# Two of four batches' experts on 15 tiles of sorted (token, expert) pairs, the other two dense in plain float32

## The chip, the cores and the metric

One program runs on all 8 cores of a Trainium2 chip. Each core computes 4 of the 32 sequences on its own; nothing is exchanged. The metric is the device time in microseconds of the slowest core. The program is written engine by engine: TensorE (PE), VectorE (DVE), ScalarE (ACT), GpSimd (POOL) and SyncE (SP, which here only issues DMAs) each work through a list in the order in which the code emits it, and meet at semaphores.

## The reference

```python
x = x + attention(layernorm(x), ...)   # 256 tokens, d 128, 16 heads of 8, distances clipped to +-64
x = x + experts(layernorm(x), ...)

# experts
gate_logits = x @ gate_kernel                      # 8 experts
top_k_weights, top_k_indices = top_k(gate_logits, 2)
weights = scatter(softmax(top_k_weights))          # zero for the other six
layer_mult = silu(x @ w0[n]) * (x @ w1[n])         # 128 -> 256, all n
output = sum over n of (layer_mult @ wo[n]) * weights[n]
```

Only two of the eight experts of a token enter its sum with a weight that is not zero.

## The kernel before

A core's work is 64 **slots**: 4 batches x 2 halves of the heads (a unit) x 8 query blocks of 32. A slot computes the scores of its block (`scores`, L513 and L522), their row maximum (`max_of`, L961, VectorE), two exponentials (L808, ScalarE), and a store of the probabilities to a scratch in HBM, from which SP loads the diagonal band back (`prel`). One slot later TensorE transposes the probabilities (`transposes`, L534) and ScalarE copies them out (`take_pT`, L816); in half of the slots POOL masks part of them (`mask_far`, L375). Five slots later TensorE transposes the band (`band_transposes`, L547); every fourth slot it forms a context (`context`, L571 to L577). Scores alternate between two pairs of PSUM banks until the experts start, and then have one pair.

Around this, tables place the steps of a batch at half slots: `PRE` (layer norm, projection L455, the stacked and spread queries; POOL's `build_a2`, L361) and `POST` (output projection, second layer norm, gate, top two). The tables are the same for each batch, 16 slots apart, so slots 12 to 27, 28 to 43 and 44 to 59 repeat one pattern, but for what a fifth batch would bring.

The experts are dense: for each of 4 batches all 8 experts for all 256 tokens. A float32 product is made of three matmuls in the fast float32 form: inputs and weights are split into a high and a low part, and the product low x low is left out (`hidden`, L598 to L600; POOL splits the weights once, L383 and L385, VectorE and ScalarE each batch's input). `HALVES` says which half of an expert (gate or linear part) stands in which slot: one half each in slots 28 to 75, two each in slots 76 to 83. After a half, `output` (L612) multiplies an earlier expert by `wo` in plain float32. ScalarE takes tanh (L839), VectorE makes the gated product (L1036, L1042: 128x512) and adds each expert with its weight to the residual (`add_expert`, L1053). From slot 28 the copies `take_rT` and `take_context` are ScalarE's, before that VectorE's. The last slot with scores is 63; in slots 64 to 83 stand 28 halves and the last batch's rest.

## Time and profile before

| | |
|---|---|
| median of 3 runs | 274.96 us (274.69 to 288.97) |
| profiled execution, its own time | 272.51 us |
| its span, slowest core (the cores: 268.0 to 270.7) | 270.7 us |
| TensorE busy | 247.8 us, 92% |
| VectorE / ScalarE / POOL busy | 176.2 / 142.3 / 89.0 us |
| chain that ended last | PE 68%, DMA 11%, DVE 10% |
| HBM read and written | 22.8 MB |

The time of a run holds what lies before the first and behind the last instruction of the span: 1.8 us here. TensorE's busy time counts its matmuls from start to modelled end, so it shows where the engine had work, not how fast it was. The chain of waits is followed from the last instruction back; its shares say which engine the end hung on.

### The profile page before, as it was taken

How to read it: one execution, taken by the hardware profiler on the slowest of the kernel's cores; microseconds unless marked ns; L12 is line 12 of the kernel's file. 1: busy time of each engine (PE TensorE's matmuls, PEld its weight loads, DVE VectorE, ACT ScalarE, POOL GpSimd, SP SyncE). 2: the span in 40 equal slices, each digit the busy share in tenths (PEclk: the TensorE clock that was granted, in tenths of full speed). 3: DMA queues.
4: the chain of work that ended last, by engine and by line, in shares of the span. 5: the costliest groups of instructions: out<-in, count | busy, mean ns of one | idle time of the engine just before them, and what ended most of it. 6: DMA issues, size and time to landing. Idle time of an engine off the chain costs nothing.

```text
span 270.7 us, 8901 instructions; the slowest of 8 cores (268.0 to 270.7 us)
## 1 busy us (share of the span) xinstructions
PE 247.8 (92%) x3470; PEld 209.1 (77%) x3470; DVE 176.2 (65%) x422; ACT 142.3 (53%) x321; POOL 89.0 (33%) x159
## 2 busy tenths in 40 slices
PE   6759979998898898999999999999999999888993
PEld 2337657786677687888998898888988889877993
DVE  4977754575576679447674686365657555379883
ACT  1135654746456475756575757575757572322220
POOL 4506999698022344702123154311111210010000
PEclk9765888999999999999999999999999999999999
DMA  6993543543455454434353444444444442000000
GB/s 120 268 281 107 114 102 74 116 118 71 101 107 118 87 105 80 75 71 91 63 91 59 88 91 96 75 90 90 73 76 88 92 92 41 2 0 4 19 2 19
DMA packets 42473, 23.40 MB, mean 86 GB/s; under 512 B 8512, under 2 KB 41664, under 8 KB 42432
## 3 DMA queue, kind: packets, MB, share of 16 engines
q1 hardware_dynamic: 42432, 22.84, 39.8%
q8 instruction: 28, 0.46, 0.8%
q14 instruction: 13, 0.11, 0.3%
HBM read 13.19 MB, written 9.63 MB: 84 GB/s over the span
## 4 chain that ended last, share of the span: by engine, by line
PE 68%; DMA 11%; DVE 10%; SPq 4%; issue 4%; ACT 2%; DVEq 0%; ACTq 0%
PE o_b L612 11%; PE pt_b L534 7%; PE s_b L522 6%; DMA pscr<-prob 6%; PE h_b L598 5%; PE rt_b L571 5%; PE s_b L513 4%; DMA prel<-pscr 4%; PE h_b L600 4%; PE h_b L599 4%; PE rt_b L547 4%; SPq L309 4%; PE rt_b L574 2%; DVE nmax L961 2%; PE lx_b L465 2%
## 5 line engine op out<-in xcount | busy, mean ns | idle before, releaser
L961 DVE TENSOR_REDUCE nmax<-s_b 128x2 f32<-128x512 f32 x50 | 34.5, 689 | 41.7 <-PE s_b L522 41.6
L808 ACT ACTIVATE prob<-s_b,nmax 128x256 f32<-128x256 f32 x100 | 42.0, 471 | 35.5 <-DVE nmax L961 35.5
L375 POOL TENSOR_TENSOR pm<-pT,tri 128x256 f32<-128x256 f32 x32 | 23.4, 732 | 91.6 <-ACT pT L816 89.7
L816 ACT ACTIVATE pT<-pt_b 128x512 f32<-128x512 f32 x64 | 38.3, 599 | 12.6 <-PE pt_b L534 11.2
L534 PE MATMUL pt_b<-small_sb,prob 128*128 128x128 f32 x256 | 39.8, 280 | 0.0
L612 PE MATMUL o_b<-wo_sb,ffn 128*128 128x128 f32 x256 | 34.2, 276 | 3.5 <-DVE resid L1053 3.4
L361 POOL TENSOR_TENSOR a<-qk,head 128x256 fp32r<-128x256 f32 x56 | 32.6, 614 | 10.1 <-ACT qk L748 10.1
L612 PEld LDWEIGHTS o_b<-wo_sb,ffn 128*128 128x128 f32 x256 | 31.2, 191 | 4.5 <-DVE ffn L1042 3.7
L598 PE MATMUL h_b<-xw_hi,w_hi 128*128 128x256 f32 x100 | 31.8, 318 | 0.0
L534 PEld LDWEIGHTS pt_b<-small_sb,prob 128*128 128x128 f32 x256 | 31.1, 146 | 0.4 <-issue 0.2
L547 PE MATMUL rt_b<-small_sb,prel 128*128 128x128 f32 x128 | 25.2, 279 | 4.2 <-DMA prel<-pscr 3.5
L824 ACT ACTIVATE rT<-rt_b 128x256 f32<-128x256 f32 x41 | 15.7, 384 | 25.2 <-PE rt_b L547 25.2
L513 PE MATMUL s_b<-qk,a 128*128 128x256 f32 x100 | 24.8, 330 | 3.8 <-DVE qk L955 3.4
L600 PE MATMUL h_b<-xw_hi,w_lo 128*128 128x256 f32 x100 | 28.2, 282 | 0.0
L599 PE MATMUL h_b<-xw_lo,w_hi 128*128 128x256 f32 x100 | 28.0, 280 | 0.0
L522 PE MATMUL s_b<-ek,a 64*32 64x72 f32 (+15 forms) x800 | 23.3, 291 | 0.0
L571 PE MATMUL rt_b<-pT,val 128*32 128x128 f32 x512 | 20.4, 275 | 1.8 <-issue 1.0
L839 ACT ACTIVATE ffn<-h_b 128x512 f32<-128x512 f32 x25 | 15.0, 601 | 11.2 <-PE h_b L600 11.2
L547 PEld LDWEIGHTS rt_b<-small_sb,prel 128*128 128x128 f32 x128 | 15.4, 142 | 6.7 <-issue 5.6
L598 PEld LDWEIGHTS h_b<-xw_hi,w_hi 128*128 128x128 f32 x100 | 18.8, 188 | 2.2 <-issue 0.7
L1036 DVE SCALAR_TENSOR_TENSOR ffn<-ffn,h_b 128x512 f32<-128x512 f32 x25 | 17.0, 681 | 5.2 <-ACT ffn L839 5.2
L1053 DVE SCALAR_TENSOR_TENSOR resid<-o_b,wf,resid 128x128 f32<-128x128 f32 x64 | 19.3, 343 | 1.3 <-PE o_b L612 1.3
(157 smaller groups left out, 489.6 us busy)
## 6 DMA issues: line engine op xcount, KB each, us to landing
prel<-pscr SPq DMA_DIRECT2D x128, 64.0 KB, 2.9
pscr<-prob SPq DMA_DIRECT2D x32, 160.0 KB, 3.0
pscr<-prob SPq DMA_DIRECT2D x16, 128.0 KB, 3.1
pscr<-prob SPq DMA_DIRECT2D x16, 96.0 KB, 3.1
prob<-w SPq DMA_DIRECT2D x1, 1024.0 KB, 11.1
ffn<-w SPq DMA_DIRECT2D x1, 1024.0 KB, 13.5
resid<-x SPq DMA_DIRECT2D x4, 128.0 KB, 5.9
out<-resid SPq DMA_DIRECT2D x4, 128.0 KB, 2.5
```

The lines of the kernel that those rows point to most:

```text
L513: mm(o[:, g2, 0:S], a2[:, u % 2, g2, QS * n:QS * n + QS, :].rearrange("p q h -> p (q h)"), qk[:, b % 2, 2 * half + g2, 1, :], start=True, ...
L522: last = mm(o[32 * i:32 * i + 32, g2, k0:k0 + width], a1[rows, u % 2, oct_, :, :].rearrange("p q h -> p (q h)"), ek[rows, c, j0:j0 + width ...
L534: last = tr(PT[:, S * g2 + P * kc:S * g2 + P * kc + P], prob[:, v % 2, n, g2, P * kc:P * kc + P], ident)
L547: last = tr(RT[:, P * g2:P * g2 + P], prel[:, n, g2, :], ident)
L571: mm(o_of(g2, m), val[:, b % 2, kc, UH * half + GH * g2 + m, :], pT[:, k, :, g2, kc, m, :], start=(kc == 0), stop=False)
L598: mm(o_m, w01_hi[:, i, e, cols], xw_hi[:, b % 2, :], start=True, stop=False)
L599: mm(o_m, w01_hi[:, i, e, cols], xw_lo[:, b % 2, :], start=False, stop=False)
L600: last = mm(o_m, w01_lo[:, i, e, cols], xw_hi[:, b % 2, :], start=False, stop=True)
L612: last = mm(OB[:, D * c:D * c + D], act_of[j % RING][:, S * m + P * c:S * m + P * c + P], wo_sb[:, e, m, :], start=(m == 0), stop=(m == NM ...
L808: f(prob[:, u % 2, n, g2, :], logits(slot)[:, g2, 0:S], ACT.Exp, bias=nmax[:, slot % 2, g2:g2 + 1], scale=1.0).then_inc(s_exp, 1)
L816: f(pT[:, hu % 2, hp, :, :, :, :].rearrange("p x c h q -> p (x c) h q"), PT[:, :].rearrange("p (a q h) -> p a h q", a=NG * NC, h=GH), ACT. ...
L961: V.tensor_reduce(nmax[:, slot % 2, :], logits(slot)[:, :, 0:S], AX.X, ALU.max, negate=True).then_inc(s_mx, 1)
```

## The change

Batches 0 and 1 no longer go through all experts. When both have been gated, VectorE turns their 2 x 512 (token, expert) pairs into row numbers of a list sorted by expert, each expert's part filled up to a multiple of 128 rows (`gate_picks`, `running_sums`, `rank` on TensorE, `route`, `route_pairs`, in slots 44 to 47). POOL scatters the normalised rows by eight indirect DMAs into a list of 15 x 128 rows in HBM, which SP filled with zeros at the start; SP loads it back in four parts. Each of the 15 **tiles** has one expert, whose number POOL reads into a register and whose weights it copies to a fixed place. TensorE computes a tile a slot from slot 52 (three in 64 to 66), ScalarE and VectorE gate it at 128x256. The results go to HBM, POOL gathers them back by eight indirect DMAs in slots 68 to 71, and VectorE adds the two rows of each token, weighted, in slot 73.

Batches 2 and 3 stay dense, with all 16 experts in slots 67 to 77 and each product one plain float32 matmul; the splitting is gone. Scores keep both pairs of banks up to slot 51. `take_rT` and `take_context` are VectorE's in all slots.

Left out below are tensors, semaphores and the small arithmetic of the routing: 17 dependent VectorE instructions of 8 to 120 columns (`running_sums` 4, `route` 7, `route_pairs` 6) and `gate_picks`, which stands in place of `gate_weights`. `TILES` maps a slot to tile numbers; `tile_hidden(k)` and `tile_output(k - 1)` stand behind each other in slot 52 + k, ahead of the band's transposes. `scatter`, `gather` and `tile_weights` are POOL's, the four functions from `rank` on TensorE's, then two of ScalarE, two of VectorE.

```diff
+TILED = 2
+TCH = TILED * NC
+NT = (2 * TILED * S + NE * (P - 1)) // P
+NJ = (NB - TILED) * NE
 WIN = R + P
...
+TILE_SLOT = 52
+ROUTE = {"PREFIX": 91, "RANK": 93, "PAIRS": 95}
+SCATTER_SLOT, TILES_IN_SLOT, GATHER_SLOT, ADD_TILES_SLOT = 48, 50, 68, 73
+TILE_ROWS = {102: range(0, 4), 111: range(4, 8), 114: range(8, 12), 120: range(12, NT)}
+TILE_PARTS = (range(0, 4), range(4, 8), range(8, 12), range(12, NT))
+TILES = {**{TILE_SLOT + t_: [t_] for t_ in range(UH * NU - TILE_SLOT)},
+         UH * NU: [NT - 3, NT - 2], UH * NU + 1: [NT - 1], UH * NU + 2: [NT]}
+OUT_SLOT = {t_ - 1: s_ for s_, ts_ in TILES.items() for t_ in ts_}
...
-FFN_SLOT = 28
-FILL = [1] * 48 + [2] * 8
+FFN_SLOT = 67
+FILL = [2] * 10
...
-HALVES[FFN_SLOT + len(FILL)] = [2 * NJ]
+HALVES[FFN_SLOT + len(FILL)] = list(range(sum(FILL), 2 * NJ + 1))
...
-        w01_hi = sb("w01_hi", [P, 2, NE, HID], F32R)
-        w01_lo = sb("w01_lo", [P, 2, NE, HID], F32R)
-        wo_sb = sb("wo_sb", [P, NE, NM, D])
...
-            return HP if slot < FFN_SLOT and slot % 2 else SP_
+            return HP if slot < TILE_SLOT and slot % 2 else SP_
...
+            sp.dma_start(xg_v, zt[:, 0:D].unsqueeze(1).to_broadcast([P, NT, D])).then_inc(s_xg0, 16)
...
+                if slot == TILES_IN_SLOT:
+                    sp.wait_ge(s_scat, 16 * TCH * 2)
+                    for i, part in enumerate(TILE_PARTS):
+                        sp.dma_start(xt[:, part.start:part.stop, :],
+                                     xg_v[:, part.start:part.stop, :]).then_inc(s_xt[i], 16)
+                for part in TILE_PARTS:
+                    if slot == OUT_SLOT[part[-1]] + 1:
+                        sp.wait_ge(s_yt, part.stop)
+                        sp.dma_start(yg_v[:, part.start:part.stop, :],
+                                     yt[:, part.start:part.stop, :]).then_inc(s_yst, 16)
+                if slot == ADD_TILES_SLOT + 1:
+                    for b in range(TILED):
+                        sp.wait_ge(s_tok, 2 * NC * (b + 1))
+                        sp.dma_start(out_v[b], resid[:, b, :, :]).then_inc(s_out, 16)
...
+            def scatter(ch, i):
+                if ch == 0 and i == 0:
+                    gp_.wait_ge(s_pos, 1)
+                    gp_.wait_ge(s_xg0, 16)
+                gp_.indirect_dma_start(xg, bass.IndirectOffsetOnAxis(ap=pos[:, ch, i:i + 1], axis=0),
+                                       xk[:, ch, :], None).then_inc(s_scat, 16)
+            def tile_weights(t):
+                if t == 0:
+                    gp_.wait_ge(s_tw, 1)
+                    gp_.wait_ge(s_w01, 32)
+                    gp_.wait_ge(s_wo_in, 16)
+                e = gp_.value_load(tile_e[0:1, t:t + 1], min_val=0, max_val=NE - 1)
+                if t >= 2:
+                    gp_.wait_ge(s_ht, t - 1)
+                gp_.tensor_copy(w_t[t % 2][:, 0:2 * HID].unsqueeze(1), w01[:, bass.ds(e, 1), :]).then_inc(s_wt, 1)
+                if t >= 2:
+                    gp_.wait_ge(s_yt_ps, t - 1)
+                gp_.tensor_copy(w_t[t % 2][:, 2 * HID:3 * HID].unsqueeze(1), wo_sb[:, bass.ds(e, 1), :]).then_inc(s_wot, 1)
+            def gather(ch, i):
+                if ch == 0 and i == 0:
+                    gp_.wait_ge(s_yst, 16 * len(TILE_PARTS))
+                gp_.indirect_dma_start(yk[:, ch, i, :], None, yg,
+                                       bass.IndirectOffsetOnAxis(ap=pos[:, ch, i:i + 1], axis=0)).then_inc(s_gath, 16)
...
+                        if slot == SCATTER_SLOT + ch // 2:
+                            scatter(ch, i)
+                        if slot == GATHER_SLOT + ch:
+                            gather(ch, i)
+                if slot == TILE_SLOT - 1:
+                    tile_weights(0)
+                for k in TILES.get(slot, []):
+                    if k + 1 < NT:
+                        tile_weights(k + 1)
...
                 for m in range(NM):
-                    cols, o_m = slice(P * m, P * m + P), o[:, S * m:S * m + S]
-                    mm(o_m, w01_hi[:, i, e, cols], xw_hi[:, b % 2, :], start=True, stop=False)
-                    mm(o_m, w01_hi[:, i, e, cols], xw_lo[:, b % 2, :], start=False, stop=False)
-                    last = mm(o_m, w01_lo[:, i, e, cols], xw_hi[:, b % 2, :], start=False, stop=True)
+                    last = mm(o[:, S * m:S * m + S], w01[:, e, HID * i + P * m:HID * i + P * m + P], xw[:, b, :],
+                              start=True, stop=True)
...
+            def rank():
+                lx_free()
+                pe.wait_ge(s_tab, 6)
+                pe.wait_ge(s_pre, TCH)
+                mm(LX[:, 0:TCH * NE], upper[:, :], picks[:, :, :].rearrange("p c e -> p (c e)"), start=True, stop=True)
+                mm(LX[:, NE:NE + TCH * NE], ones[:, :], sums_to[:, :, :].rearrange("p c e -> p (c e)"),
+                   start=False, stop=True, skip_group_check=True).then_inc(s_rank_ps, 1)
+                lx_taken.append((s_rowof, 1))
+            def tile_rows_T(part):
+                lx_free()
+                pe.wait_ge(s_xt[part[0] // 4], 16)
+                for k, t in enumerate(part):
+                    last = tr(LX[:, P * k:P * k + P], xt[:, t, :], ident)
+                last.then_inc(s_xtT_ps, 1)
+                lx_taken.append((s_xtT, part[0] // 4 + 1))
+            def tile_hidden(t):
+                o = HP[:, t % 2, :]
+                pe.wait_ge(s_wt, t + 1)
+                if t % 4 == 0:
+                    pe.wait_ge(s_xtT, t // 4 + 1)
+                if t < 2:
+                    pe.wait_ge(s_exp, NG * TILE_SLOT)
+                else:
+                    pe.wait_ge(s_ug_t, t - 1)
+                for i in range(2):
+                    for m in range(NM):
+                        last = mm(o[:, HID * i + P * m:HID * i + P * m + P],
+                                  w_t[t % 2][:, HID * i + P * m:HID * i + P * m + P], xtT[:, t % 8, :], start=True, stop=True)
+                last.then_inc(s_ht, 1)
+            def tile_output(t):
+                pe.wait_ge(s_ug_t, t + 1)
+                pe.wait_ge(s_wot, t + 1)
+                if t >= 1:
+                    pe.wait_ge(s_yt, t)
+                for m in range(NM):
+                    last = mm(OB[:, 0:D], act_t[t % 2][:, P * m:P * m + P],
+                              w_t[t % 2][:, 2 * HID + D * m:2 * HID + D * m + D], start=(m == 0), stop=(m == NM - 1))
+                last.then_inc(s_yt_ps, 1)
...
-            def take_rT(t):
-                hu, hp = divmod(t, HU)
-                act.wait_ge(s_rt_ps, t + 1)
-                if hu >= 2:
-                    act.wait_ge(s_pv, hu - 1)
-                f(rT[:, hu % 2, hp, :], RT[:, 0:S], ACT.Copy).then_inc(s_rt, 1)
...
+            def tile_tanh(t):
+                act.wait_ge(s_ht, t + 1)
+                if t >= 2:
+                    act.wait_ge(s_yt_ps, t - 1)
+                f(act_t[t % 2], HP[:, t % 2, 0:HID], ACT.Tanh, scale=0.5).then_inc(s_th_t, 1)
+            def take_tile(t):
+                act.wait_ge(s_yt_ps, t + 1)
+                f(yt[:, t, :], OB[:, 0:D], ACT.Copy).then_inc(s_yt, 1)
...
+            def tile_silu(t):
+                dve.wait_ge(s_th_t, t + 1)
+                V.scalar_tensor_tensor(act_t[t % 2], act_t[t % 2], 1.0, HP[:, t % 2, 0:HID],
+                                       ALU.add, ALU.mult).then_inc(s_ag_t, 1)
+                dve.wait_ge(s_ag_t, t + 1)
+                V.tensor_tensor(act_t[t % 2], act_t[t % 2], HP[:, t % 2, HID:2 * HID],
+                                ALU.mult).then_inc(s_ug_t, 1)
+            def add_tiles(ch, i):
+                b, c = divmod(ch, NC)
+                k = 2 * ch + i
+                dve.wait_ge(s_gath, 16 * TCH * 2)
+                if k > 0:
+                    dve.wait_ge(s_tok, k)
+                V.scalar_tensor_tensor(resid[:, b, c, :], yk[:, ch, i, :], gp[:, b, i, c:c + 1],
+                                       resid[:, b, c, :], ALU.mult, ALU.add).then_inc(s_tok, 1)
```

How the instructions stand now is shown at two places. The first is POOL in slots 48 to 51. `a` is the query operand, `stk2` and `stk3` the semaphores of its source, `pm` the masked part, `ffn` holds the tile's weights. Before:

```order
L361 TENSOR_TENSOR a<-qk,head 128x256 [waits s_s,s_stk2]
L361 TENSOR_TENSOR a<-qk,head 128x256 x3
L350 TENSOR_TENSOR resid<-resid,bout_far 128x256 [waits s_xn,s_bout]
L361 TENSOR_TENSOR a<-qk,head 128x256 [waits s_s,s_stk3]
L361 TENSOR_TENSOR a<-qk,head 128x256 x3
```

These are batch 2's builds, in slots 32 and 33; those of slots 48 and 49 read alike but for the residual. Now, in slots 48 to 51:

```order
L424 TENSOR_TENSOR a<-qk,head 128x256 [waits s_s,s_stk2]
L424 TENSOR_TENSOR a<-qk,head 128x256 x3
L447 DMA xg<-xk,pos 1920x128 [waits s_xg0,s_pos]
L447 DMA xg<-xk,pos 1920x128 x3
L424 TENSOR_TENSOR a<-qk,head 128x256 [waits s_s,s_stk3]
L424 TENSOR_TENSOR a<-qk,head 128x256 x3
L447 DMA xg<-xk,pos 1920x128 x4
L438 TENSOR_TENSOR pm<-pT,tri 128x256 [waits s_pv,s_pt]
L455 TENSOR_LOAD tile_e [waits s_wo_in,s_w01,s_tw]
L455 ISA x2
L458 ISA
L458 COPY ffn<-w 128x512
```

Four scatters stand behind each build; the mask of an earlier slot stands ahead of the next tile's register load and copy.

The second is TensorE in slot 54, from its last scores: before, with half an expert:

```order
L522 MATMUL s_b<-ek,a 32x104 x2
L669 MATMUL lx_b<-small_sb,cT 128x128 [waits s_cT,s_a1]
L669 MATMUL lx_b<-small_sb,cT 128x128 x3
L598 MATMUL h_b<-xw_hi,w_hi 128x256 [waits s_ag]
L599 MATMUL h_b<-xw_lo,w_hi 128x256
L600 MATMUL h_b<-xw_hi,w_lo 128x256
L598 MATMUL h_b<-xw_hi,w_hi 128x256
L599 MATMUL h_b<-xw_lo,w_hi 128x256
L600 MATMUL h_b<-xw_hi,w_lo 128x256
L547 MATMUL rt_b<-small_sb,prel 128x128 [waits s_cT,s_rt]
```

And now, with tile 2 and the output of tile 1:

```order
L617 MATMUL s_b<-ek,a 32x104 x2
L801 MATMUL lx_b<-small_sb,cT 128x128 [waits s_cT,s_a1]
L801 MATMUL lx_b<-small_sb,cT 128x128 x3
L734 MATMUL h_b<-xtT,ffn 128x128 [waits s_ug_t,s_wt]
L734 MATMUL h_b<-xtT,ffn 128x128 x3
L744 MATMUL o_b<-ffn 128x128 [waits s_yt,s_wot,s_ug_t]
L744 MATMUL o_b<-ffn 128x128
L642 MATMUL rt_b<-small_sb,prel 128x128 [waits s_cT,s_rt]
```

The slot's expert work now waits twice: for POOL's copy (`s_wt`), and for the gating of the tile of the slot before (`s_ug_t`), which VectorE does behind this slot's row maximum.

## Rows read from the trace of the kernel before

**Rows 1.** The page's first line.

```profile
span 270.7 us, 8901 instructions; the slowest of 8 cores (268.0 to 270.7 us)
```

**Rows 2.** Windows: length; busy us of PE, PEld, DVE, ACT, POOL; PEclk.

```profile
60.00:100.00 40.00, 36.04 (x640) 28.61 (x642) 25.93 (x65) 24.31 (x56) 14.75 (x25) 1.00 0.49 100
...
180.00:220.00 40.00, 39.58 (x624) 34.61 (x622) 25.43 (x66) 25.73 (x61) 6.79 (x10) 1.00 0.43 84
```

**Rows 3.** Timeline, VectorE (start, length): row maxima of slots 12, 20, 28, 52, 63.

```profile
51.80 0.69 DVE L961 TENSOR_REDUCE nmax<-s_b 128x2 f32<-128x512 f32 x1 [0.81 <-PE s_b L522]
...
73.98 0.69 DVE L961 TENSOR_REDUCE nmax<-s_b 128x2 f32<-128x512 f32 x1 [0.81 <-PE s_b L522]
...
96.08 0.68 DVE L961 TENSOR_REDUCE nmax<-s_b 128x2 f32<-128x512 f32 x1
...
181.06 0.69 DVE L961 TENSOR_REDUCE nmax<-s_b 128x2 f32<-128x512 f32 x1 [1.93 <-PE s_b L522]
...
218.26 0.69 DVE L961 TENSOR_REDUCE nmax<-s_b 128x2 f32<-128x512 f32 x1 [0.75 <-PE s_b L522]
```

**Rows 4.** Timeline of TensorE, tail: an expert's first matmul, its output, the next.

```profile
255.94 0.36 PE L598 MATMUL h_b<-xw_hi,w_hi 128*128 128x256 f32 x1
...
257.45 1.05 PE L612 MATMUL o_b<-wo_sb,ffn 128*128 128x128 f32 x8
...
258.26 0.36 PE L598 MATMUL s_b<-xw_hi,w_hi 128*128 128x256 f32 x1
```

**Rows 5.** Timeline of TensorE: the four instructions of the plain float32 projection.

```profile
70.27 1.13 PE L455 MATMUL lx_b<-xnT,wqkv_sb 128*128 128x256 f32 x4
```

**Rows 6.** Timeline of slot 54: scores, pT's copy, the mask, the maximum.

```profile
187.95 0.48 PE L513 MATMUL s_b<-qk,a 128*128 128x256 f32 x2
...
188.23 0.60 ACT L816 ACTIVATE pT<-pt_b 128x512 f32<-128x512 f32 x1
...
188.90 0.73 POOL L375 TENSOR_TENSOR pm<-pT,tri 128x256 f32<-128x256 f32 x1 [4.50 <-ACT pT L816]
...
188.91 0.69 DVE L961 TENSOR_REDUCE nmax<-s_b 128x2 f32<-128x512 f32 x1 [1.33 <-PE s_b L522]
```

**Rows 7.** Groups by form, VectorE: count, busy us, mean ns, idle before.

```profile
L980 DVE TENSOR_TENSOR resid<-lx_b,resid 128x256 f32<-128x256 f32 x4 | 1.7, 424 | 1.2 <-PE lx_b L685 1.2
```

**Rows 8.** Groups by form, POOL: query build, mask, weight split, power.

```profile
L361 POOL TENSOR_TENSOR a<-qk,head 128x256 fp32r<-128x256 f32 x56 | 32.6, 614 | 10.1 <-ACT qk L748 10.1
...
L375 POOL TENSOR_TENSOR pm<-pT,tri 128x256 f32<-128x256 f32 x32 | 23.4, 732 | 91.6 <-ACT pT L816 89.7 <-PE s_b L522 1.9
...
L383 POOL CAST w_hi<-ffn 128x256 fp32r<-128x256 f32 x8 | 3.2, 398 | 0.0
...
L345 POOL TENSOR_TENSOR rstd<-vare,mhalf 128x2 f32<-128x2 f32 x4 | 2.8, 708 | 0.3
```

**Rows 9.** SP's timeline, then the page's DMA issues (KB each, us to landing).

```profile
162.97 0.38 SPq L299 DMA_DIRECT2D pscr<-prob  x1
...
pscr<-prob SPq DMA_DIRECT2D x32, 160.0 KB, 3.0
...
prob<-w SPq DMA_DIRECT2D x1, 1024.0 KB, 11.1
```

**Rows 10.** Windows early on, with the granted clock (PEclk).

```profile
36.00:38.00 2.00, 0.35 (x2) 0.11 (x2) 0.69 (x1) 1.41 (x4) 1.84 (x4) 1.00 0.71 182
...
40.00:42.00 2.00, 2.00 (x6) 1.53 (x7) 0.69 (x1) 0.84 (x2) 1.92 (x4) 0.50 0.45 78
```

**Rows 11.** Timeline of VectorE: one small instruction beside POOL's build, and alone.

```profile
99.72 0.66 DVE L1029 TENSOR_SCALAR wb<-small_sb,topf,gp 128x8 f32<-128x8 f32 x1
...
248.27 0.28 DVE L1029 TENSOR_SCALAR wb<-small_sb,topf,gp 128x8 f32<-128x8 f32 x1
```

**Rows 12.** Timeline of TensorE: a context begins, and what follows it.

```profile
76.16 0.64 PE L571 MATMUL rt_b<-pT,val 128*32 128x128 f32 x16 [0.37 <-issue]
...
77.83 0.39 PE L481 MATMUL lx_b<-qk_hi,sel 128*128 128x256 f32 x1
```

More of the change, by code:

```diff
@@ L715, in _ @@
                 chain(2 * slot)
+                for k in TILES.get(slot, []):
+                    if k < NT:
+                        tile_hidden(k)
+                    if k > 0:
+                        tile_output(k - 1)
                 for h in HALVES.get(slot, []):
```

250 lines of the change are left out of this document (162 added, 88 removed).

## The prediction

> **What bounds the kernel now.** The first view is the page's head: a span of 270.7 us on the slowest core [rows 1]. The windows by stage come next. Between 60 and 100 us, where TensorE has attention alone, it is busy 36.04 of 40 us; between 180 and 220 us, where every slot also holds half an expert, 39.58 of 40 [rows 2]. So expert work fills holes that attention leaves, and then sets the pace. The third view is the row maximum of each slot on VectorE, which dates the slots [rows 3]: slots 12 to 27, without experts, take 96.08 - 51.80 = 44.3 us; slots 28 to 51, with 24 half experts, take 181.06 - 96.08 = 85.0; slots 52 to 62 take 37.2; what follows slot 63's maximum takes 52.4. I cost the change stage by stage on this ruler, since it moves expert work between stages.
>
> **Prices on TensorE.** A dense expert takes 2.32 us in the tail: 1.51 for its twelve split matmuls, 0.81 for its eight output instructions of 128 columns [rows 4]. Plain float32 issues each matmul as two instructions. The one such matmul of 256 columns is the projection: its four instructions span 1.13 us, and with 0.38 for the last alone and 0.1 for the start they stand 0.214 apart [rows 5]. Eight make 1.71, plus 0.1: 1.81 instead of 1.51, and the expert becomes 2.62. A tile has eight first-layer instructions of 128 columns at half that, 0.86, and four output ones, 0.43: 1.29, with 0.09 for its transpose 1.38. In all 32 x 2.32 = 74.2 us become 16 x 2.62 + 15 x 1.38 = 62.6. TensorE loses 11.6 us of work; the question is what waiting comes in.
>
> **Start.** POOL loses 32 weight-splitting instructions, for which nothing waits. SP gains a zero fill of 0.98 MB ahead of the first band stores. The nearest row, a 1 MB load, lands in 11.1 us in a full queue [rows 9]; the fill ends during slots 0 to 2, whose bands are needed at slot 5. TensorE already waits for bands between 36 and 38 us [rows 10], so some shows: **+1** (-1 to +4).
>
> **Slots 28 to 51 lose their experts.** They repeat the phases of slots 12 to 27 and again 12 to 19: 44.3 + (73.98 - 51.80 = 22.2) = 66.5 us, less about 1 for the projection of a fifth batch that doesn't exist. Against 85.0: **-19.5** (-20.5 to -16).
>
> **Routing.** Slots 45 to 47 get 17 small dependent VectorE instructions. The nearest row is 0.28 each alone, and 0.66 for the same instruction beside POOL's building of the queries [rows 11]. At 0.2 to 0.28 they are 3.4 to 4.8 us in three slots whose VectorE also takes spreads of the queries; I take **+2.5** (0 to +6). The Trainium skill (SBUF — State Buffer, "SBUF: two separate sides") says the port pair of VectorE and GpSimd is an exclusive lock; rows 11 agree (0.28 against 0.66). By that rule a scatter whose descriptors GpSimd writes could wait too, which is the first rival.
>
> **Scatter and load.** The eight scatters stand on POOL behind the two query builds of slots 48 and 49 (four instructions of 0.614, 2.4 us each [rows 8]). Call one scatter's time on POOL c. Counted from slot 48's maximum, the first build ends at 1.1 (my estimate), then 4c, the second build 2.3, 4c, landing 3.0, SP's issue 0.4, the load of the first tiles 3.0 [rows 9]: 9.8 + 8c. TensorE reaches the transposes of these rows in slot 51: three slots at the mean of 44.3 / 16 are 8.3, without the row transposes of a fifth batch 7.5. It stalls 2.3 + 8c. No row shows c. Below stands SP's issue of a store, 0.38 [rows 9], above a whole store to its landing, 3.0: stalls of 5.3 and 26. I take c = 1.0, nearer the issue since the scatters are asynchronous, and above it since POOL's shortest arithmetic is already 0.7 [rows 8]: **+10.3** (+5.3 to +26). The Trainium skill (DMA: Bandwidth & Descriptors, "Anatomy of one DMA — SWDGE (gpsimd) path") fits 2.0 us + bytes/436e3 per DMA; if eight of 64 KB ran one after the other by it, c would be 2.15 and this term 19.5.
>
> Such an idle has a second price: TensorE waited 1.97 us within 36 to 38 us, and its granted clock was 0.50 in 40 to 42, 1.2 GHz instead of 2.4 [rows 10]. I add **+3** (0 to +6.5) for slots run at the lower level.
>
> **Tile slots 52 to 62.** One tile a slot fits TensorE's time, but not its waits. Count from the start of scores, from the trace of slot 54 [rows 6]. The maximum starts at 0.96 and ends at 1.65; the two gating instructions of 256 columns, 0.42 each [rows 7], stand behind it on VectorE, so output may start at 2.7; 0.43 of output, then 0.6 of band and probability transposes: a slot of 3.75 us. Where a context of 1.7 us [rows 12] comes first, cT's copy of 0.42 delays gating, and it is 5.2. Slot 52 has no output: 2.9. So 2.9 + 7 x 3.75 + 3 x 5.2 + 1 for other waits = 45.8.
>
> POOL's program order adds more. In eight slots of 51 to 62 POOL masks (732 ns) before it loads the next tile's expert number and copies its weights. The mask waits for pT, whose copy ends 0.88 us into the next slot [rows 6]; then mask 0.73, register load, copy of 512 columns. The copy of 256 is 0.40 [rows 8], so 512 takes 0.62 to 0.8. For the load no row exists: I take 0.7, from POOL's 708 ns for two columns [rows 8], between nothing and 2. The hidden matmuls then start at 3.1 instead of 0.85 and the slot ends at 5.1: +1.35 in four slots, +1.8 in slot 52, +0.4 in two context slots = 7.6 (3.5 to 14). The stage: 53.4 against 37.2, **+16.3** (+8.6 without POOL's part, +23 at the upper).
>
> **Tail.** Slot 63 has the same delay, 5.1 against about 3: +2.1. Tiles 12 to 14 are 3.9. Before, 14 experts stood here, 32.5; now 16 at 2.62 = 41.9: +9.4. Waits for additions stay; the gathers have six slots, some 19 us, for store 3 + 8c + 3 = 14, and hide. **+15** (+10 to +18).
>
> **Sum:** 1 - 19.5 + 2.5 + 10.3 + 3 + 16.3 + 15 = +28.6. The profiled execution took 272.5 us (span 270.7), so 301; the median of the runs shown, 274.96, stands 2.4 above it: **303 us**. What a measurement of this kernel can tell from no change is about 2%, 269.5 to 280.5.
>
> **Rivals.**
> *Slow scatters and gathers.* c = 3.0, its upper bound. For: eight indirect DMAs share one engine that is also copying. Against: they need not wait for one another. The stall grows by 16; the gathers take 24 + 6 us against 19, and VectorE's adding blocks 11: 303 + 27 = 330, 318 at c = 2.
> *POOL's chain hides.* The register load is nearly free or the mask's wait falls into waits already there: 16.3 becomes 8.6 and slot 63 keeps its time, 293.
> *The lower clock stays.* In tile slots TensorE works 2.9 of 3.75 to 5.1 us, below the 36.04 of 40 that kept 1.00 in rows 2. If half the tile stage's 35 us of work doubles, +17: 320.
> *Faster.* One mechanism: TensorE's queue always has something ready, so only its work counts, which fell by 11.6: 275 - 11.6 = 263. Its place is the wait ahead of tile output in slots 53 to 66; it decides if the waits of slots 28 to 66 stay under 6 us together. For: 92% busy before. Against: rows 2 show 4 us idle in 40 with attention alone, and rows 6 a VectorE chain twice as long as the tile's hidden matmuls.
> *The stall is absent* and POOL hides: 303 - 13 - 9 = 281, at best 277, no change.
>
> **How the numbers follow.** Forecast 0.45 (own range 294 to 313), slow indirect DMAs 0.15, POOL hidden 0.2, lower clock 0.08, stall absent 0.08, faster 0.04. Range: 284 to 322. Faster 0.04; within 2% 0.07, from most of the absent stall; slower 0.89.
>
> **What would show it.** Slot 52's maximum stands near 179 us; TensorE idles about 10 us in slot 51 with its wait ended by the load of xt, and the granted clock falls behind it. In slots 52 to 55 and 60 to 63 TensorE waits for POOL's weight copies, in slots 56 to 59 for VectorE's gating. Float32 hidden matmuls stand 0.214 us apart. If slot 51 shows no wait, c is wrong; if tile slots pitch near 2.9 us, both chain terms are.

## The result, and the profile after

The changed kernel takes **317.35 us** (median of 4 runs, 315.19 to 318.11) against 274.82 for the kernel before in the same session; the ratio is **1.159**, with a 95% interval of 1.149 to 1.169. The forecast was 303 us, the range 284 to 322. Direction and range held, the size did not, and 317 lies above the range of the forecast's own mechanism, 294 to 313. On the profiled execution the loss is 318.11 - 272.5 = 45.6 us, where the sum gave 28.6. The head of the page of the changed kernel answers to [rows 1]: the span (core 1) is 45.3 us longer, TensorE's share is lower, and 19% of the last chain is "issue", time in which an engine waited for nothing that the profile shows.

```profile
span 316.0 us, 8623 instructions; the slowest of 8 cores (292.0 to 316.0 us)
PE 256.8 (81%) x3285; PEld 206.5 (65%) x3285; DVE 183.7 (58%) x462; ACT 128.1 (41%) x283; POOL 103.0 (33%) x178
PEclk9959999999999769999759769999999996998998
PE 43%; issue 19%; DVE 13%; DMA 10%; POOL 6%; SPq 3%; ACT 3%; POOLq 1%; DVEq 0%; ACTq 0%
```

The view by core says something that the page doesn't. Before, the eight cores ended within 2.7 us (268.0 to 270.7). Now the median of the first die (cores 0 to 3) stands 8 to 13 us behind that of the second (cores 4 to 7), in each of the four executions:

```profile
core 1: 316.0 us, clock 0.916
core 7: 292.0 us, clock 0.932
die 0 (median of its cores): 309.8 us, clock 0.928
die 1 (median of its cores): 297.7 us, clock 0.929
```

The same ruler as in the prediction, the row maximum on VectorE, dates slots 28, 44, 48, 52 and 63 (start, duration, engine, line, operation). They answer to [rows 3].

```profile
97.16 0.69 DVE L1100 TENSOR_REDUCE nmax<-s_b 128x2 f32<-128x512 f32 x1
145.69 0.69 DVE L1100 TENSOR_REDUCE nmax<-s_b 128x2 f32<-128x512 f32 x1
162.20 0.69 DVE L1100 TENSOR_REDUCE nmax<-s_b 128x2 f32<-128x512 f32 x1
187.02 0.69 DVE L1100 TENSOR_REDUCE nmax<-s_b 128x2 f32<-128x512 f32 x1 [1.75 <-PE s_b L617]
234.04 0.69 DVE L1100 TENSOR_REDUCE nmax<-s_b 128x2 f32<-128x512 f32 x1 [0.64 <-PE s_b L617]
```

By stage, the profiled core 1 against core 2 of the kernel before, forecast and then measured: to slot 28, +1 and +1.1; slots 28 to 51, -19.5 + 2.5 + 10.3 + 3 = -3.7 and +4.9 (89.9 us against 85.0; on the other seven cores 82.8 to 87.2); slots 52 to 62, +16.3 and +9.8 (47.0 against 37.2); behind slot 63's maximum, +15 and +29.5 (81.9 against 52.4). On the second die the last one is +20.1 (72.5). So one stage was priced too high, and two too low.

In the tables below, stages are differences of these maxima, read in the same way in each run: A is slots 28 to 44, B 44 to 48, C 48 to 52, D 52 to 63, T what follows slot 63's maximum. Sessions differ by up to 4 us in the kernel before (271.0 to 274.8), so each run is told by its excess over the kernel before that ran beside it; the changed kernel's own is **+42.5**. Where one die ran slower in most executions of a kernel, by the kernel's own doing or by a disturbance, the median of all its runs stands, without an interval.

| us | A | B | C | D | T, first die | T, second die |
|---|---|---|---|---|---|---|
| before | 57.3 | 14.2 | 13.5 | 37.2 | 52.5 | 52.5 |
| changed | 44.4-48.6 | 16.2-16.5 | 21.3-24.8 | 47.0-47.6 | 79.3-81.9 | 72.5-72.7 |
| without tiles | 42.0-44.6 | 9.7-11.5 | 9.6-12.1 | 32.1 | 61.2-61.9 | 61.4-62.8 |
| tiles, nothing moved | 44.4-48.6 | 16.0-16.6 | 19.2-22.4 | 47.3-47.8 | 71.0-72.7 | 71.0-72.5 |
| plain DMAs | 44.3-49.8 | 16.1-16.6 | 19.7-21.7 | 47.3-47.6 | 71.0-72.5 | 71.0-72.5 |

The spread of A in the lines with tiles is clock: in the changed kernel it is 48.5 and 48.6 on the two cores whose granted clock is 0.50 for 10.2 us of it, 44.4 on the three lowest, where it stays 1.00.

### The profile page after: what moved, and what is told of

Read it like the earlier page. It is cut to its first block, busy times and chain, and to the rows that moved or that the text cites. A ratio compares the mean times of both kernels' runs of the same rounds, so it can differ in the third digit from the quotient of the medians.

```text
span 316.0 us, 8623 instructions; the slowest of 8 cores (292.0 to 316.0 us)
## 1 busy us (share of the span) xinstructions
PE 256.8 (81%) x3285; PEld 206.5 (65%) x3285; DVE 183.7 (58%) x462; ACT 128.1 (41%) x283; POOL 103.0 (33%) x178
## 3 DMA queue, kind: packets, MB, share of 16 engines
q0 software_dynamic: 512, 1.05, 1.1%
## 4 chain that ended last, share of the span: by engine, by line
PE 43%; issue 19%; DVE 13%; DMA 10%; POOL 6%; SPq 3%; ACT 3%; POOLq 1%; DVEq 0%; ACTq 0%
DMA pscr<-prob 6%; PE pt_b L629 5%; PE o_b L701 4%; PE s_b L688 4%; PE rt_b L666 4%; PE h_b L688 3%; SPq L358 3%; PE rt_b L642 3%; POOL xg L447 3%; DVE a L1044 2%; DMA prel<-pscr 2%; PE h_b L734 2%; PE s_b L617 2%; PE o_b L744 2%; PE rt_b L669 2%
## 5 line engine op out<-in xcount | busy, mean ns | idle before, releaser
L940 ACT ACTIVATE prob<-s_b,nmax 128x256 f32<-128x256 f32 x76 | 31.9, 471 | 41.9 <-DVE nmax L1100 41.8
L1266 DVE COPY rT<-rt_b 128x256 f32<-128x256 f32 x64 | 26.9, 420 | 34.0 <-PE rt_b L642 34.0
L424 POOL TENSOR_TENSOR a<-qk,head 128x256 fp32r<-128x256 f32 x56 | 33.0, 622 | 11.9 <-ACT qk L889 11.9
L940 ACT ACTIVATE prob<-h_b,nmax 128x256 f32<-128x256 f32 x52 | 21.9, 472 | 17.2 <-DVE nmax L1100 15.8
L1100 DVE TENSOR_REDUCE nmax<-h_b 128x2 f32<-128x512 f32 x26 | 17.9, 689 | 11.6 <-PE h_b L617 10.6
L642 PEld LDWEIGHTS rt_b<-small_sb,prel 128*128 128x128 f32 x128 | 15.7, 149 | 13.5 <-issue 10.6
L701 PEld LDWEIGHTS o_b<-wo_sb,ffn 128*128 128x128 f32 x128 | 17.1, 199 | 8.7 <-DVE ffn L1247 7.4
L701 PE MATMUL o_b<-wo_sb,ffn 128*128 128x128 f32 x128 | 17.8, 284 | 5.9 <-DVE resid L1258 5.9
L734 PE MATMUL h_b<-xtT,ffn 128*128 128x128 f32 x120 | 16.7, 282 | 5.9 <-POOL ffn L458 5.9
L666 PEld LDWEIGHTS rt_b<-pT,val 128*32 128x32 f32 x512 | 13.8, 113 | 8.7 <-issue 8.6
L734 PEld LDWEIGHTS h_b<-xtT,ffn 128*128 128x128 f32 x120 | 14.6, 191 | 7.5 <-POOL ffn L458 7.3
L688 PE MATMUL s_b<-xw,w 128*128 128x256 f32 x64 | 17.1, 415 | 0.0
```

Of the source, the lines that this page charges most:

```text
L424: gp_.tensor_tensor(a2[:, u % 2, g2, cols, :], qk[:, b % 2, g, 0, cols].bitcast(F32).unsqueeze(2).to_broadcast([P, R, GH]), head4[:, :].un ...
L642: last = tr(RT[:, P * g2:P * g2 + P], prel[:, n, g2, :], ident)
L666: mm(o_of(g2, m), val[:, b % 2, kc, UH * half + GH * g2 + m, :], pT[:, k, :, g2, kc, m, :], start=(kc == 0), stop=False)
L688: last = mm(o[:, S * m:S * m + S], w01[:, e, HID * i + P * m:HID * i + P * m + P], xw[:, b, :], start=True, stop=True)
L701: last = mm(OB[:, D * c:D * c + D], act_of[j % RING][:, S * m + P * c:S * m + P * c + P], wo_sb[:, e, D * m:D * m + D], start=(m == 0), st ...
L734: last = mm(o[:, HID * i + P * m:HID * i + P * m + P], w_t[t % 2][:, HID * i + P * m:HID * i + P * m + P], xtT[:, t % 8, :], start=True, s ...
```

## Experiments

**1. Without the tiles.** In the slots' loops every call of the two batches' expert work is left out:

```diff
-                if hs == ROUTE["PREFIX"]:
-                    running_sums()
...
-                    tile_hidden(k)
-                    tile_output(k - 1)
...
-                            scatter(ch, i)
-                            gather(ch, i)
```

> The changed kernel with everything for the first two batches' experts left out: no routing, no scatters, no tiles, no gathers (their output is the attention's). Left are attention and 16 dense experts in plain float32. By the prediction's ruler: start 97.2, slots 28 to 51 at 65.5 to 67, slots 52 to 62 at 11 x 2.77 = 30.5, tail 52.4 - 32.5 + 41.9 = 61.8: a span of 255 to 257, a time of 257 to 259 us, up to 265 if stretches of attention alone run at the lower clock. Then the 15 tiles, 20.7 us of TensorE's work, cost the changed kernel about 58 us. Rival (the dense part and the attention slots carry the loss, the tiles little): 275 us or more.

Measured 266.4 us (261.7 to 271.6), -7.4 against before. The table's third line is the clean floor. The tail is 61.2 to 62.8 against 61.8 worked out, so the price of the dense part held. A + B + C is 61.4 to 64.6 where the prediction had 65.5. The 266.4 us are above even the 265 that were allowed for a lower clock, and the trace points elsewhere. The 16 slots 12 to 27 ran 42 to 47 us on different cores, and on the six with 44 us or more TensorE waits 2.4 to 5.0 us there for loads of the band (`prel`), on the other two at most 0.3; the granted clock fell in these slots on two cores only, for 3.4 and 6.8 us. Against this floor the 15 tiles, 20.7 us of TensorE's work, cost the changed kernel 50 us (42.5 + 7.4).

**2. Tiles, but no rows moved.** The loads read x, and scatters, stores and gathers are gone:

```diff
-                    sp.wait_ge(s_scat, 16 * TCH * 2)
...
-                        sp.dma_start(xt[:, part.start:part.stop, :],
-                                     xg_v[:, part.start:part.stop, :]).then_inc(s_xt[i], 16)
+                            sp.dma_start(xt[:, t0:part.stop, :],
+                                         x_t[:, t0 % 8:t0 % 8 + n_, :]).then_inc(s_xt[i], 16)
```

> The changed kernel with routing and tile arithmetic kept, but no scatters and no gathers: the tiles take their 15 x 128 rows straight from x, their outputs are not stored, and the additions read them where they lie. Theory (moving rows costs a wait of 9 us in slot 51, 2 to 3 us in the context of slot 49, about 7 in the context of slot 69, and some clock behind each): 317 - 9 - 2.5 - 7 - 2 = about 297 us (294 to 301), and no context longer than 1.9 us. Rival (the moves are hidden, and the loss is in tile waits and the dense tail): 308 us or more.

Measured 306.1 us (304.9 to 308.1), +32.3: 10 us below the changed kernel, not 20, so neither number came. The contexts were short but for a lower clock (up to 2.9 us in slot 49 between the starts of the first and last matmul; at the full level it is 1.52), yet stage C stayed at 19 to 22 us. The reason is one row of TensorE's waits, here on core 3: the wait in slot 51 is still there, for rows that no scatter writes. SP's own rows say why (start, duration, queue):

```profile
PE lx_b L717 <- DMA xt<-x: 6.3, 1, 6.3
...
166.14 5.31 SPq L349 DMA_DIRECT2D pscr<-prob  x2
171.54 1.85 SPq L359 DMA_DIRECT2D prel<-pscr  x4
173.44 2.08 SPq L372 DMA_DIRECT2D xt<-x  x4
```

SP issues the load in slot 50, behind that slot's band store, which waits for the slot's exponential, and behind four band loads of 1.85 us together. TensorE needs the rows at 171.4 (where the scores of slot 51 end); they are issued at 173.4 and land at 177.7. On the eight cores this wait is 5.8 to 7.9 us; in the changed kernel 6.7 to 9.0. The scatters add about 1.

**3. Scatters kept, rows loaded from x.** Only the load changes: its source is x, and it no longer waits for the scatters.

> The changed kernel, its scatters and gathers all running, but the tiles' rows loaded from x, so that no load waits for a scatter. Theory (the wait in slot 51 is exposed in full, and has a price in clock behind it): the 9 us wait goes, 305 to 308 us; contexts in slots 49 and 69 stay slow on some cores. Rival (the wait only gives its time to another wait, of the band stores that stand behind it on SP or of VectorE's backlog): 313 us or more.

Measured 318.3 us (315.4 to 326.1), +44.5. The theory fell, by the cause just named: waits of 5.6 to 8.1 us for the load stand in slot 51 on all cores. The rival's number came, though not by its mechanism; nothing took the wait's place, it never went.

**4. Tiles two slots later.** This moves the first reader of the rows by two slots and their load by one:

```diff
-TILE_SLOT = 52
+TILE_SLOT = 54
-SCATTER_SLOT, TILES_IN_SLOT, GATHER_SLOT, ADD_TILES_SLOT = 48, 50, 68, 73
+SCATTER_SLOT, TILES_IN_SLOT, GATHER_SLOT, ADD_TILES_SLOT = 48, 51, 68, 73
-TILE_ROWS = {102: range(0, 4), 111: range(4, 8), 114: range(8, 12), 120: range(12, NT)}
+TILE_ROWS = {106: range(0, 4), 115: range(4, 8), 118: range(8, 12), 124: range(12, NT)}
...
-         UH * NU: [NT - 3, NT - 2], UH * NU + 1: [NT - 1], UH * NU + 2: [NT]}
+         UH * NU: [10, 11], UH * NU + 1: [12, 13], UH * NU + 2: [14], UH * NU + 3: [15]}
```

> The changed kernel with tiles from slot 54 instead of 52, the transposes of their rows two slots later, the load of the rows one slot later, and five tiles instead of three in the tail. Theory (the wait in slot 51 is a load issued too late for its first reader: with rows taken from x it was still 6.3 of 9.0 us, because SP reaches the load only behind the band store of slot 50): 1 to 3 us of wait remain ahead of the first transposes, slots 48 to 63 lose 9 to 11 us, the tail gains 4: 310 to 312 us. Rival (the wait follows the load wherever it stands, because SP issues it behind the exponential of its slot): the wait stays above 6 us, the whole at 318 or more.

The wait is gone on the first die and 2.1 to 4.0 us on the second, and stage C falls from 21.3-24.8 to 11.9-17.9. That settles the stall: it is a matter of where the load and its first reader stand. But the time is 315.0 us (309.1 to 316.9), +43.5, no gain: D rises to 48.1 to 52.9, and T to 86 on the first die and 74 to 76 on the second, since five tiles stand there now. What C gave came back in D and T: on core 0 C falls by 4.8 us while D and T rise by 1.6 and 7.5, on core 6 by 9.0 against 2.5 and 3.4.

**5. Plain DMAs for the indirect ones.** The same sixteen transfers of 128 rows of 512 bytes, from SP, to fixed rows:

```diff
+                            sp.dma_start(xg_v[:, 2 * ch + i, :], xk[:, ch, :]).then_inc(s_scat, 16)
...
+                            sp.dma_start(yk[:, ch, i, :], yg_v[:, 2 * ch + i, :]).then_inc(s_gath, 16)
```

> The changed kernel with each of the eight indirect scatters and eight indirect gathers replaced by a plain DMA of the same 128 rows of 512 bytes, issued by SP to fixed places (rows are not sorted). POOL moves nothing. Theory (TensorE is starved of instructions while POOL issues indirect DMAs, and the scatters' pace on POOL makes the stall): no context longer than 1.9 us in slots 49 and 69 on any core, the wait in slot 51 falls from 9 to 0 to 4 us since SP's eight issues of 0.4 start already in slot 48; 317 - 6 - 9 - 2 = 300 us (295 to 303). Rival 1 (any burst of DMAs beside an instruction fetch starves TensorE): contexts in slot 69 stay at 5 us or more on the first die, 307 or more. Rival 2 (the load of rows just written is what is slow): the wait in slot 51 stays above 6 us.

Measured 307.7 us (304.6 to 310.1), +33.9: 8.6 below the changed kernel, and 1.6 above the run with nothing moved, whose range (304.9 to 308.1) lies inside this one's. So moving the rows costs by itself nothing that these runs can tell, and the other 8 to 9 us go with the indirect form on POOL; this edit changes the form and the issuing engine together, and experiment 8 separates them. No context is above 2.9 us, and T is 71.0 to 72.5 on both dies. The wait in slot 51 is 5.2 to 7.5 us, which is the second rival's sign, and the reason is again SP's place, not fresh rows.

**6. Weights ahead of the mask on POOL.**

```diff
+                for k in TILES.get(slot, []):
+                    if k + 1 < NT:
+                        tile_weights(k + 1)
                 if 0 <= t < UH * NU and 2 <= t % UH < 6:
                     mask_far(t)
```

> The changed kernel; on POOL the next tile's number and weights stand ahead of the mask in each slot instead of behind it. Theory (TensorE's five waits of 0.9 to 1.5 us for POOL's copies in slots 52 to 63 come from the mask ahead of them): the stage from slot 52's maximum to slot 63's falls from 47.0 to 41 us, the whole from 317 to 311. Rival (the gating on VectorE, which stands as late, takes the wait's place): the stage stays at 45 us or more, the whole within 2 us of 317.

Measured 310.1 us (306.7 to 312.3), ratio to before 1.138 (1.130 to 1.145), +38.6. TensorE's waits in stage D, on core 1 of the changed kernel and then of this one (engine, line, releaser: us, times, longest):

```profile
PE h_b L734 <- POOL ffn L458: 4.4, 4, 1.5
PE o_b L744 <- DVE ffn L1226: 0.2, 1, 0.2
```

```profile
PE o_b L744 <- DVE ffn L1226: 2.3, 6, 0.6
```

POOL's waits vanish and half of their time comes back as gating waits: D falls from 47.0 to between 43.6 and 45.0. Both the theory and the rival had a part.

**7. Indirect scatters alone, in the kernel before.** Sixteen scatters that nobody reads:

```diff
+                gp_.indirect_dma_start(xg, bass.IndirectOffsetOnAxis(ap=pos[:, k:k + 1], axis=0),
+                                       wo_sb[:, k, 0, :], None).then_inc(s_scat, 16)
...
+                    if slot in (48 + k // 4, 68):
+                        move(slot, k)
```

> The kernel before with 16 indirect scatters of 128 rows of 512 bytes added on POOL, to rows of a scratch tensor that nobody reads: eight in slots 48 and 49, beside the context of slot 49, and eight released by the band transposes of slot 67, beside the context of slot 69. Theory (POOL's indirect DMAs starve TensorE inside its 64 small context matmuls): without any tile, wait or lower clock, the contexts of slots 49 and 69 take 3 to 9 us on cores of the first die instead of 1.5, and the kernel 274 + 5 to 12 us. Rival (it takes the changed kernel's own state, such as a lower clock or its instruction fetch at that place): contexts of 1.9 us or less, 274 to 276.

Measured **288.6 us** (287.4 to 289.9) against 271.0 (270.1 to 273.0): +17.6 us for transfers of 1 MB in all that no engine waits for, more than the theory's 5 to 12. The contexts of slots 49 and 69 take 4.7 to 5.8 and 3.6 to 7.5 us on cores 0 to 3, and 1.52, as before, on cores 4 to 7. The whole price is on one die:

```profile
die 0 (median of its cores): 283.8 us, clock 0.954
die 1 (median of its cores): 267.2 us, clock 0.976
```

On the first die C is 18.0 to 22.0 against 13.5, and T 60.8 to 62.6 against 52.5; on the second every stage from slot 28 on is that of before to 0.1 us. It is so in all six executions (281.1 to 287.9 us on cores 0 to 3, 266.5 to 270.0 on cores 4 to 7), and in none of the twelve of the kernel before and the ten of experiment 8 that ran beside them. The second stretch on core 3 (PE) beside POOL's scatters shows how it looks: one to four matmuls, then an idle "issue" of about 1.05 us for which the profile shows no wait.

```profile
238.97 0.41 PE L593 MATMUL rt_b<-rT,ev 128*32 128x128 f32 x4 [0.47 <-issue]
240.44 0.37 PE L593 MATMUL rt_b<-rT,ev 128*32 128x128 f32 x1 [1.06 <-issue]
...
241.96 0.44 PE L596 MATMUL rt_b<-pm,evfar 128*32 128x64 f32 x4 [1.07 <-issue]
243.44 0.27 PE L596 MATMUL rt_b<-pm,evfar 128*32 128x64 f32 x1 [1.04 <-issue]
```

It is not TensorE alone. On the same core VectorE waits 8.5 us for scores whose matmuls had ended 2 us before its start at 179.90, just behind the last scatter's packets (179.46), and the profile calls the end of that wait "remote", that is, it finds no instruction and no DMA of this core that gave the signal. Row by row: the last score group, VectorE's maximum, and the sums of such waits.

```profile
177.38 0.50 PE L541 MATMUL s_b<-ek,a 64*32 64x136 f32 x16
...
179.90 0.69 DVE L980 TENSOR_REDUCE nmax<-s_b 128x2 f32<-128x512 f32 x1 [8.46 <-remote]
...
DVE nmax L980 <- remote: 11.5, 2, 8.5
ACT cT L851 <- remote: 10.5, 1, 10.5
```

The word is a clean mark. In all eight traces of kernels with indirect DMAs (the changed one, experiments 3, 4, 6, 7 and 10, both forms of 9) it stands among the waits of each of cores 0 to 3 and of none of cores 4 to 7. In the kernel before and in experiments 1, 2, 5, 8 and 11, which have none, it stands on no core.

**8. The same sixteen, plain, still from POOL.** Here `gp_.dma_start(xg_v[:, k, :], wo_sb[:, k, 0, :])` stands in the place of the indirect call.

> As the run with 16 added indirect scatters, but with 16 plain DMAs of the same rows, still issued by POOL. If POOL's writing of descriptors is what starves TensorE, indirect or not: the same long contexts. If it takes the indirect form: contexts of 1.9 us or less, 274 to 276 us.

Measured 271.9 us (270.7 to 273.3), ratio 1.0035 (1.0005 to 1.0065), and no long context. Four of them take POOL 2.40 us, 0.6 each, where the indirect ones take 0.96 and a gap of 0.27. It takes the indirect form.

**9. Gathers later.** Two forms; in both the additions of the tiles' rows also move, ahead of the thirteenth dense expert, and the store of their result to the end. In the first, POOL's gathers wait for the fifth dense expert's output, `gp_.wait_ge(s_wo, 5)`:

> The changed kernel; POOL's gathers wait until the fifth dense expert's output, long after the last context product, and the additions of tile rows stand ahead of the thirteenth expert. Theory (small context matmuls are starved beside indirect DMAs, the large ones of dense experts hardly): the context of slot 69 takes 1.9 us or less on every core, the tail of the first die falls from 79 to 82 us to 73, where the second die's is, the whole from 317 to 310. Rival 1 (any TensorE work is starved beside them): experts of 2.6 us take 4 or more while the gathers run, and the whole stays at 315 or more. Rival 2 (the context of slot 69 is slow for another reason, such as an instruction fetch): it stays slow on the first die.

Measured 321.5 us (312.6 to 323.3), +50.0. The context of slot 69 was short on every core, as the theory said, but T was 82.4 to 83.4 on both dies. The cause was my edit: the last batch's reciprocal root stood behind the waiting gathers in POOL's order, and VectorE's normalisation and then TensorE waited for it:

```profile
268.32 0.94 POOL L467 DMA_INDIRECT xt<-yg,pos  x1 [0.27 <-issue]
...
270.38 0.60 DVE L1133 TENSOR_SCALAR cn<-resid,mv,rstd 128x128 f32<-128x128 f32 x2 [9.31 <-POOL rstd L408]
```

The second form puts the gathers behind that root, and lets them wait for the last context's normalisation (`s_cn`) instead:

```diff
-                        if slot == GATHER_SLOT + ch:
+                        if slot == 76:
```

> The changed kernel, its gathers held until the last context is normalised and, in POOL's program order, behind the last batch's reciprocal root (in the first form of this run that root stood behind them, and TensorE and VectorE waited 9.7 us for it); the additions of tile rows stand ahead of the thirteenth expert. Theory: no context of slot 69 above 1.9 us, and dense experts beside the gathers keep 2.6 us, since their matmuls are few and large; tail 73 us on both dies, the whole 310. Rival (TensorE starves on whatever it runs beside indirect DMAs): the contexts are short but the experts stretch, the tail stays at 79 or more.

Measured 312.7 us (310.4 to 314.1), ratio 1.152 (1.141 to 1.163), +41.7. Contexts of slot 69 are short everywhere; T is 71.6 to 73.0 on the second die and 73.8 to 79.1 on the first. So the rival holds: on the first die whatever runs beside the gathers is held up, here ScalarE's tanh (remote, 8.2 us in two waits on core 3) and VectorE's copy of the gate's logits:

```profile
275.89 0.17 DVE L1138 COPY lg<-lx_b 128x16 f32<-128x16 f32 x1 [3.21 <-remote]
```

**10. Three edits together** (6, 4 and the second form of 9).

> The changed kernel with the three edits together: weights ahead of masks on POOL, tiles from slot 54 with their load and transposes later, gathers held behind the last context. If their prices add (6 + 2 to 6 + 7): 298 to 302 us, still 9% above the kernel before, since routing (6.7 us), tile slots and the tail's tiles remain. Rival (they give their time to one another's waits): 307 or more.

Measured 304.2 us (301.0 to 308.7), ratio 1.119 (1.112 to 1.126), +33.2: 9.3 better than the changed kernel, between theory and rival, and the best form of it that ran. It is still far behind the kernel before.

**11. Plain float32 in the kernel before.** One matmul on `w01_hi` and `xw_hi` in place of three.

> The kernel before, with the first layer of all 32 dense experts as one plain float32 matmul in place of the three on split parts (it multiplies the rounded high parts alone). Theory (2.62 instead of 2.32 us an expert, and TensorE's work is on the path in every slot with an expert): 274 + 9.6 = 284 us; rival (holes in slots 28 to 51 take up the 12 experts there): 274 + 6 = 280; rival (two instructions in place of three cost the same): 274.

Measured 280.2 us, ratio 1.028 (1.022 to 1.034), +8.6 in the medians and +6.7 in the stages from slot 28 on: 2.9 for 12 experts in slots 28 to 51, 1.1 in D, 2.7 for the 14 of the tail. That is 0.2 an expert, not the 0.3 by which its matmuls grew, because waits that were there take up the rest: in the tail TensorE's waits for additions fall from 3.4 us to 1.6 (core 2).

## Where the prediction held and where it missed, point by point

**Start: can't be told.** +1.1 against +1 is luck, one core against another. In the changed kernel slot 28's maximum stands at 88.9 to 98.4 us on the eight cores, median 95.1; before at 93.4 to 96.1, median 95.2. Over all traces the medians are 93.1 to 95.2 in the four without the zero fill and 91.9 to 99.3 in the ten with it. A cost of some 2 us fits these and is not shown.

**Slots 28 to 51 without experts: right, with a gap.** The floor of experiment 1 is a little lower than forecast, 61.4 to 64.6 against 65.5. In the changed kernel A is 2.4 us above it on the fastest cores, whose clock stays full in both kernels (44.4 against 42.0), and 6.6 on the two where the clock fell longest. The ruler, slots 12 to 27, has no gating of a batch in it, and the one-hot rows of the first batch's gates, like the second's in B, are new against it; that they are the 2.4 us no run shows by itself. I moved a ruler from a stretch that lacked this work.

**Routing: mis-sized.** B is 6.6 us above the floor where 2.5 was forecast (0 to 6). The 17 instructions came as priced, some 3.6 us of VectorE's time, but the first group below, which the ruler lacked, is 2.5 us more. The four one-hot rows take 0.46 each here.

```profile
149.72 1.85 DVE L1170 TENSOR_SCALAR oh<-small_sb,topf 128x8 f32<-128x8 f32 x4
151.61 0.61 DVE L1173 TENSOR_TENSOR picks<-oh 128x16 f32<-128x16 f32 x1
...
153.54 0.57 DVE L1181 TENSOR_TENSOR sums_to<-sums_to,picks 128x8 f32<-128x8 f32 x3
```

TensorE feels it in two waits, both for VectorE to empty the shared bank `lx_b`, the second ahead of the ranks' matmul; on seven of the cores such waits come to 3.1 to 3.4 us in B, and in experiment 1 there is none.

```profile
PE lx_b L576 <- DVE a L1044: 1.9, 1, 1.9
PE lx_b L710 <- DVE a L1044: 1.2, 1, 1.2
```

Much of the rest of the 6.6 is clock, by the estimate below. I had priced the chain as a sum of instructions; it is a round trip between two engines that makes TensorE wait.

**The stall: near its size, by another cause.** Forecast 10.3 for the stall and 3 for clock; C is 12.6 us above the floor (22.3 against 9.7, medians), 6.7 to 9.0 of them the wait itself and much of the rest lower clock. That the two sums agree is in part luck: the step that made the first, 2.3 + 8c with c = 1.0 and a load of 3.0 us, had both numbers wrong and missed what binds. One reason given for c = 1.0 was also misread: the shortest POOL row of [rows 8] is the 398 ns of the weight split, not 0.7 us. Measured: c is 0.96 of POOL and 0.27 of gap, 1.23; the load takes 5.6 us to land where [rows 9] had given 3.0 for a store; and with no scatter at all 6.3 of the wait remain, since SP comes to the load only behind slot 50's exponential and band loads. I had counted the load from the scatters' landing and never asked when SP's own program reaches it. Core 1 of the changed kernel:

```profile
175.46 0.38 SPq L348 DMA_DIRECT2D pscr<-prob  x1
175.93 1.85 SPq L358 DMA_DIRECT2D prel<-pscr  x4
177.82 2.08 SPq L370 DMA_DIRECT2D xt<-xg  x4
183.29 1.09 PE L719 MATMUL lx_b<-small_sb,xt 128*128 128x128 f32 x4 [8.99 <-DMA xt<-xg]
```

**Clock: right behind the stall, missed ahead of it.** After 7.3 idle of 8 us TensorE's granted clock was 0.52, 1.2 GHz, for some 4 us of work, then 1.00 again (windows: length, TensorE busy with its count, the other engines, PEclk, DMA). It answers to [rows 10]; work done at half the clock for 4 us is 2 us lost. But the clock had fallen once before, in no term of the sum. On every core, from about the routing's two waits on, it was at half its level for 10.2 to 13.7 us, in slots 46 to 49, though TensorE was busy nearly all of that time: the first row below is core 1.

```profile
153.70:167.40 13.70, 12.47 (x120) 9.95 (x119) 7.28 (x24) 5.29 (x11) 6.33 (x8) 0.50 0.31 65
...
176.00:184.00 8.00, 0.71 (x4) 0.74 (x5) 0.95 (x2) 1.44 (x3) 0.00 (x0) 0.60 0.76 185
184.00:188.00 4.00, 3.99 (x30) 2.94 (x28) 1.12 (x2) 1.45 (x3) 1.36 (x3) 0.52 0.15 44
188.00:192.00 4.00, 3.98 (x96) 3.61 (x96) 2.21 (x3) 2.23 (x6) 1.50 (x3) 1.00 0.46 99
```

In the 8.0 us ahead of it TensorE had been busy 6.10 at 1.00. In experiment 1, without routing and tiles, the clock stays at 1.00 from slot 44 to 51 on all cores. Of B 5.6 to 8.5 us ran at half, of C 11.0 to 15.3. Half of that busy time, an estimate of what the first stretch lost on core 1, is some 6 us, split between B and C; the forecast's +3 had only the part behind the stall.

**Tile slots: mechanism right, size too large.** 9.8 against 16.3 (the addends as written give 16.2). TensorE waits for POOL's copies in five of the eight slots that were named, 54, 55, 60, 62 and 63, and not in 56 to 59; in slot 52, priced at 1.8, there is no wait, and the gating waits told for 56 to 59 did not show. Two terms were too large. The register load and all of the gap around it is 0.26 us, not 0.7, in several slots nothing is seen of it, and the copy takes 0.61 where 0.8 stood. So the hidden matmuls of slot 54 start 2.3 us behind the slot's scores (196.88 - 194.59), not 3.1:

```profile
186.38 0.72 POOL L438 TENSOR_TENSOR pm<-pT,tri 128x256 f32<-128x256 f32 x1 [10.74 <-ACT pT L948]
187.36 0.61 POOL L458 COPY ffn<-w 128x512 f32 x1 [0.26 <-issue]
...
196.88 1.16 PE L734 MATMUL h_b<-xtT,ffn 128*128 128x128 f32 x8 [0.88 <-POOL ffn L458]
```

And the gating wait of 0.24 us was nearly nothing: behind a wait for POOL, TensorE arrives late at it. I had added two delays that overlap; experiment 6 shows the second coming out (2.3 us) when the first goes. POOL's part was worth 3 us of the stage, not 7.6.

**Tail: the step that failed.** Forecast +15; measured +20 on the second die and +27 to +29.5 on the first. The dense experts came as priced (floor 61.4, 9 above before; 9.4 forecast). The three tiles with slot 63's delay took up to 7.3 where 6 stood: from slot 63's maximum to the first dense matmul it is 6.3 us on core 7 of experiment 1 (up to 7.9 on others) and 13.6 on every core of experiment 2. The additions of tile rows, for which I had no term, take VectorE 3.5 us in a row and show as a wait of TensorE:

```profile
281.81 1.13 PE L701 MATMUL o_b<-wo_sb,ffn 128*128 128x128 f32 x8 [2.31 <-DVE resid L1258]
```

And "the gathers hide" was wrong on the first die by 7 to 9 us, in a way that no term held. Their own time hid; what they did to TensorE did not. From the first matmul of slot 69's context to the next work core 1 took 8.9 us, core 7 took 1.7, each beside its own gathers (core 1, then core 7):

```profile
256.04 0.43 PE L669 MATMUL rt_b<-rT,ev 128*32 128x128 f32 x5 [1.04 <-issue]
256.49 0.94 POOL L466 DMA_INDIRECT xt<-yg,pos  x1 [0.27 <-issue]
257.53 0.29 PE L669 MATMUL rt_b<-rT,ev 128*32 128x128 f32 x1 [1.06 <-issue]
...
261.93 0.31 PE L672 MATMUL rt_b<-pm,evfar 128*32 128x64 f32 x1 [0.40 <-issue]
```

```profile
239.31 0.65 PE L666 MATMUL rt_b<-pT,val 128*32 128x128 f32 x16
239.38 0.94 POOL L466 DMA_INDIRECT xt<-yg,pos  x1 [0.27 <-issue]
239.75 0.43 PE L669 MATMUL rt_b<-rT,ev 128*32 128x128 f32 x8
```

**The rivals.** Slow indirect DMAs had the right suspect and the wrong mechanism: they are quick on POOL (1.23 us, not 3), and slow the other engines. By an estimate from the fit of the Trainium skill (DMA: Bandwidth & Descriptors, "Anatomy of one DMA — SWDGE (gpsimd) path") eight of them, one behind the other, would stand 2.15 us apart; in the trace they are issued 1.23 apart, so they do not wait for one another. The lower clock did not stay in the tile slots: of stage D 0.3 to 2.2 us ran at half. POOL's chain hid in part.

## What to carry to other kernels

Before costing a transfer that feeds a late stage, read off when the issuing queue reaches it in its own program order: behind what wait, behind which other issues. That alone can be the wait, and a faster producer then buys nothing. Work saved on the busiest engine (11.6 us here) is worth less than the holes it used to fill and the hand-overs it brings: 15 tiles of 1.38 us cost 50 us over a kernel without them. And compare dies, not only the slowest core: a loss in every run on one die that the other doesn't show, for the same program, can't come from the order of instructions alone. Last, read the granted clock of every stretch, also where the engine looks busy: waits of 3 us for a small chain were followed by 10 to 14 us at half the clock.
